# Filling a block-diagonal matmul operand by DMA instead of by masked copies, in a gated delta-rule transformer block

## The chip, the core and the metric

The kernel runs on one core of one Trainium2 chip. The metric is device time in microseconds (us) of one execution, as the median of several runs. The engines are PE (TensorE, matrix products; PEld is its weight load), DVE (VectorE), ACT (ScalarE), POOL (GpSimd) and SP (SyncE, which here only issues DMA transfers). Each engine runs its own instructions strictly in order and waits on semaphores.

## What is computed

The input is x of shape [16, 512, 256] in f32. It passes a pre-norm block of gated delta-rule attention with 16 heads of width 16, a GELU feed-forward layer, a layer norm with a last linear map, and residuals. Cut to what matters here:

```python
def _step(Sm, inputs):                    # scan over 512 positions, state Sm: [b, h, 16, 16]
    q_t, k_t, v_t, beta_t = inputs
    Sk = jnp.einsum('bhde,bhe->bhd', Sm, k_t)
    delta = v_t - Sk
    Sm = Sm + beta_t[..., None] * jnp.einsum('bhd,bhe->bhde', delta, k_t)
    o_t = jnp.einsum('bhde,bhe->bhd', Sm, q_t)
    return (Sm, o_t)
...
h = rmsnorm(x, ln1_scale); h = gdn_attention(h, ...); x = h + residual
h = rmsnorm(x, ln2_scale); h = gelu(h @ w1 + b1) @ w2 + b2; return h + residual
...
x = x + attn_block(layernorm(x)); x = x + ffn(layernorm(x))
```

## The kernel before

The 512 positions are cut into 16 chunks of C = 32. Inside a chunk the recurrence is solved in closed form: with the Gram matrix of the chunk's keys and beta, a triangular 32 x 32 matrix T is inverted for each of the 256 pairs of batch row and head (a pair is called a lane). Then U = T R, where R is the values minus what the old state gives for the keys; U updates the state and gives the outputs. Numbers that need more than f16 are split in a high and a low f16 part (z = 0, 1), and a product is three matmuls (`mm3`, line 270): high by high, high by low, low by high. So all matmuls of these steps stand under line 270 in the profile, and are told apart by their tiles.

Three stages of three chunks are interleaved by hand in one order per engine (`pe_chunk`, `act_chunk`, `dve_chunk`, `pool_chunk`, with SP's loop): stage A of chunk c+1 (norms, projections, Gram matrices), the recurrence of chunk c, and stage D of chunk c-1 and c-2 (output projection, feed-forward, store). Chunks 2 to 13 run in a hardware loop of two chunks a turn.

The inversion for chunk c+1 is done by POOL (`pool_inverse`, lines 1192 to 1211): 31 steps of one product (line 1207, into `prod`) and one subtraction (line 1211), on f32 operands of 62 to 512 elements a partition. It starts when DVE has turned the Gram matrices (`dve_lanes`, line 929), and runs while the other engines work on the recurrence of chunk c. The buffer `regI` holds four parts: `al`, `tl`, `gram` and, before the change, `tt`.

The recurrence of a chunk goes so. DVE turns T into lanes (`dve_t_turn`, line 935, into `tf`, which shares `kk`), ACT writes T's high half to `tt` (`act_t`, line 643), DVE the low half (`dve_t`, line 943), each in two instructions of half the lanes. The 16 batch rows are worked in four quarters r = 0 to 3, and for each r:

- `tblk` (128 partitions; z, 16 units, 4 quadrants, 32 columns) is T's block-diagonal operand: 128 x 128 blocks with four 32 x 32 matrices on the diagonal. ACT fills its high half (`act_t_blocks`, line 649) and DVE its low half (`dve_t_blocks`, line 949), each by four instructions of 512 elements a partition, one for each quadrant q: the whole of the quarter's `tt`, times a column `quad_col[:, q]` that is one on the partitions of quadrant q and zero elsewhere. So the zeros off the diagonal are written anew each time, and there is one buffer.
- PE forms U (`pe_u`, 48 matmuls `ps<-rr,tblk`), which waits for both halves of `tblk`, for R (`r_ready`) and for the U blocks of the quarter before (`ublk_ready`).
- ACT and DVE split U (`act_u` line 659, `dve_u` line 983), and DVE writes the masked `ub` (line 989, four instructions).
- PE updates the state (48 matmuls `ps<-uc,kjb`, then `ds_done`) and the outputs (48 matmuls `ps<-pt,ub`), `pe_s_and_o`; both wait for `ub`.
- Between these DVE prepares the next quarter: the transposed and masked keys `kjb` (`dve_kj`, lines 973 and 977, which wait for `ds_done` since they overwrite `kjb`), the low part of the outputs (line 996), R of a later quarter (lines 958, 961, 966) and the masked state `sblk` (line 916).

DVE ends the chunk's recurrence with the last `ub` and the scaled inputs of chunk c+2 (`dve_norm3`, line 825), and PE then turns these (`pe_turn`, line 302), which starts the next chunk's projections.

Of the kernel before, what the change touches and what calls it, by code (L numbers as in the profile page):

```python
# [13 lines left out]
C = 32  # L14
# [89 lines left out]
def gated_delta_block(nc, A):  # L104
    x, out = A["L0_attn_x"], A["out"]
    ctx = ExitStack()
    with ctx:
# [55 lines left out]
        tt = regI[:, 3 * part:4 * part].bitcast(F16).rearrange("p (z l i) -> p z l i", z=2, i=C)  # L163
# [10 lines left out]
        tblk = sb("tblk", [P, 2, UN, Q4, C], F16)  # L174
# [41 lines left out]
        th_split, tl_split = sem("th_split"), sem("tl_split")  # L216

        sh_ready, sblk_ready, ksqs_done = sem("sh_ready"), sem("sblk_ready"), sem("ksqs_done")
        rj_ready, rh_ready, r_ready = sem("rj_ready"), sem("rh_ready"), sem("r_ready")
        thi_ready, tlo_ready = sem("thi_ready"), sem("tlo_ready")  # L220
# [45 lines left out]
        def mm3(out_, lh, rh, first, last=True, skip=False):  # L266

            passes = ((0, 0), (0, 1), (1, 0))
            for n, (a, b) in enumerate(passes):
                ins = nc.tensor.matmul(out_, lh(a), rh(b), start=first and n == 0,  # L270
                                       stop=last and n == 2, skip_group_check=skip)
            return ins

# [100 lines left out]
        def pe_u(pe, c, r):  # L374

            pe.wait_ge(thi_ready, c * G4 + r + 1)
            pe.wait_ge(tlo_ready, c * G4 + r + 1)
            pe.wait_ge(r_ready, c * G4 + r + 1)
            pe.wait_ge(ublk_ready, c * G4 + r)
            for b in range(BG):  # L380
                for g in range(KT):
                    for hh in range(HH):
                        u = (b * KT + g) * HH + hh
                        ins = mm3(ubank[:, u * E:(u + 1) * E],
                                  lambda z: tblk[:, z, u, :, :].rearrange("p q i -> p (q i)"),
                                  lambda z: rr16[:, z, r % 2, b * KT + g, hh * E:(hh + 1) * E], True)
# [252 lines left out]
        def act_t(act, c):  # L639
            for h in range(LQ):  # L640
                act.wait_ge(t_turned, c * LQ + h + 1)
                ls = slice(h * lanes_of, (h + 1) * lanes_of)
                nc.scalar.activation(tt[:, 0, ls, :], tf[:, ls, :], ACT.Copy).then_inc(th_split, 1)
# [70 lines left out]
        def act_chunk(act, c, k, t=True, a=True, d=True, o=True):  # L714
# [57 lines left out]
            act_t_blocks(act, c, 3)  # L772
# [165 lines left out]
        def dve_t(dve, c):  # L938
            for h in range(LQ):
# [3 lines left out]
                V.tensor_tensor(tt[:, 1, ls, :], tf[:, ls, :], tt[:, 0, ls, :], ALU.subtract).then_inc(tl_split, 1)  # L943
# [124 lines left out]
        def dve_chunk(dve, c, k, t=True, a=True, d=True, o=True):  # L1068
# [55 lines left out]
            dve_t_blocks(dve, c, 0)  # L1124
            dve_s_blocks(dve, c, 2)
            dve_u(dve, c, 0)
            dve_t_blocks(dve, c, 1)
# [3 lines left out]
            dve_t_blocks(dve, c, 2)  # L1131
# [8 lines left out]
            dve_t_blocks(dve, c, 3)  # L1140
# [108 lines left out]
        def _(sp):  # L1249
# [23 lines left out]

# [171 lines left out]
        def _(dve):  # L1445
# [41 lines left out]
            dve_lanes(dve, 0)  # L1487
            dve_norm1(dve, 1)
# [57 lines left out]
```

## Time and profile before

| what | value |
|---|---|
| time, median of 3 runs | 2193.43 us (2191.71 to 2197.46) |
| the profiled execution's own time | 2193.16 us |
| its span, from the first to the last instruction | 2191.4 us |
| busy DVE, PE, POOL, ACT | 84%, 62%, 54%, 41% of the span |
| mean granted TensorE clock | 0.757 of full speed |

The profile is of one execution. Its rows below give times in us from the span's start unless they say ns. A busy share is a mean over stages with different limits, so a stage has to be read by itself, with what each engine waited for.

### The profile page before, as it was taken

Reading aid. Unit: us, or ns where it says so; the run is one execution under the profiler, and the core shown is the slowest. Engines: PE = TensorE matmul, PEld = TensorE weight load, DVE = VectorE, ACT = ScalarE, POOL = GpSimd, SP = SyncE. Lnnn points to the kernel's source line nnn. Section 1 sums busy time; section 2 is a strip of 40 time slices with the busy share of each in tenths; the row PEclk is TensorE's granted clock in tenths of the full one; section 3 lists DMA queues with packets and bytes.
Section 4 is the critical chain, followed back from the end, with each engine's and each line's share of the span. In section 5 each row is a group of like instructions: output and inputs, shape, how many; then the busy total and the mean of one; then the engine's idle time right before and its main releaser. Section 6 shows DMA issues by size and latency. Waiting matters only on the chain.

```text
span 2191.4 us, 45305 instructions
## 1 busy us (share of the span) xinstructions
PE 1355.9 (62%) x17829; PEld 1021.5 (47%) x17829; DVE 1833.9 (84%) x3192; ACT 893.7 (41%) x1836; POOL 1183.9 (54%) x1211
## 2 busy tenths in 40 slices
PE   3423757565675855757566685756668575565686
PEld 2322545444454544445444464544455454444464
DVE  5699797988979798897978979798897989889562
ACT  3322534435353352535335253443535345253343
POOL 2669283663918457192754918367391745829300
PEclk8655868778686777878677696877868688796788
DMA  4000001001010000101001010000101000000000
GB/s 104 10 0 1 11 1 30 1 1 30 1 31 1 11 20 2 30 2 30 2 2 30 2 30 1 22 11 1 29 2 31 1 6 25 1 20 2 20 10 12
DMA packets 33415, 31.81 MB, mean 15 GB/s; under 512 B 5923, under 2 KB 32933, under 8 KB 33189
## 3 DMA queue, kind: packets, MB, share of 16 engines
q1 hardware_dynamic: 33188, 28.75, 5.1%
q8 instruction: 148, 2.42, 0.4%
q14 instruction: 79, 0.64, 0.1%
HBM read 20.34 MB, written 8.39 MB: 13 GB/s over the span
## 4 chain that ended last, share of the span: by engine, by line
DVE 38%; POOL 21%; issue 18%; PE 17%; ACT 5%; SPq 0%; DVEq 0%; POOLq 0%; DMA 0%; ACTq 0%
PE ps L270 14%; POOL regI L1211 9%; POOL prod L1207 9%; DVE tblk L949 5%; DVE kjb L977 5%; DVE ub L989 4%; DVE sblk L916 3%; DVE kblk L889 3%; DVE kqm L883 3%; DVE kk L935 3%; DVE regI L929 2%; DVE kj L973 1%; POOL regI L1192 1%; ACT tblk L649 1%; DVE ptmp L899 1%
## 5 line engine op out<-in xcount | busy, mean ns | idle before, releaser
L1211 POOL TENSOR_TENSOR regI<-regI,prod 128x62 f32<-128x62 f32 (+15 forms) x496 | 465.2, 938 | 38.9
L1207 POOL TENSOR_TENSOR prod<-regI 128x62 f32<-128x62 f32 (+15 forms) x496 | 441.1, 889 | 38.9
L1166 POOL TENSOR_TENSOR pt<-ptmp,pt 128x512 f16<-128x512 f32 x60 | 77.2, 1286 | 534.6 <-ACT pt L629 534.6
L270 PE MATMUL ps<-rr,tblk 128*128 128x16 f16 x3072 | 91.1, 174 | 375.3 <-issue 199.0
L270 PE MATMUL ps<-w,gg 128*128 128x256 f16 x1536 | 277.1, 358 | 0.0
L270 PEld LDWEIGHTS ps<-rr,tblk 128*128 128x128 f16 x3072 | 87.0, 104 | 385.2 <-issue 377.6
L270 PE MATMUL ps<-hd,w 128*128 128x256 f16 x1536 | 244.4, 329 | 2.4 <-DVE hd L1025 2.0
L655 ACT ACTIVATE rr<-rj 128x256 f16<-128x256 f32 x64 | 26.8, 418 | 509.0 <-DVE rj L961 508.2
L949 DVE TENSOR_SCALAR tblk<-regI,quad_col 128x512 f16<-128x512 f16 x256 | 224.3, 935 | 0.0
L270 PEld LDWEIGHTS ps<-w,gg 128*128 128x128 f16 x1536 | 185.8, 126 | 79.2 <-issue 22.2
L270 PEld LDWEIGHTS ps<-hd,w 128*128 128x128 f16 x1536 | 176.1, 118 | 48.9 <-DVE hd L1025 2.4
L989 DVE TENSOR_SCALAR ub<-uc,quad_col 128x512 f16<-128x512 f16 x256 | 192.3, 811 | 6.9
L1173 POOL TENSOR_TENSOR gg<-ge,gg 128x512 f16<-128x512 f32 x64 | 82.3, 1286 | 205.8 <-ACT gg L706 205.8
L270 PE MATMUL ps<-kqm,kblk 128*128 128x128 f16 x1536 | 115.5, 242 | 121.7 <-DVE ptmp L899 84.6
L977 DVE TENSOR_SCALAR kjb<-kj,quad_col 128x512 f16<-128x512 f16 x256 | 179.4, 761 | 2.3
L270 PEld LDWEIGHTS ps<-kqm,kblk 128*128 128x128 f16 x1536 | 104.9, 110 | 135.3 <-DVE kblk L889 69.0
L649 ACT ACTIVATE tblk<-regI,quad_col 128x512 f16<-128x512 f16 x256 | 163.3, 716 | 0.0
L270 PE MATMUL ps<-hf,wqkv 128*128 128x512 f16 x576 | 145.6, 407 | 14.7 <-issue 8.3
L704 ACT ACTIVATE ge<-ps,b_cols 128x256 f32<-128x256 f32 x256 | 122.6, 479 | 71.6 <-PE ps L270 71.3
L270 PE MATMUL ps<-uc,kjb 128*128 128x16 f16 x3072 | 89.3, 171 | 88.8 <-DVE ub L989 88.8
L270 PE MATMUL ps<-kq,sblk 128*128 128x64 f16 x1536 | 71.1, 213 | 105.1 <-DVE of L996 63.4
L916 DVE TENSOR_TENSOR sblk<-st,head_mask 128x1024 f16<-128x1024 f16 x128 | 135.1, 1095 | 1.1
(150 smaller groups left out, 2871.5 us busy)
## 6 DMA issues: line engine op xcount, KB each, us to landing
xa<-in_L_attn_x_dram SPq DMA_DIRECT2D x64, 128.0 KB, 2.8
xd<-in_L_attn_x_dram SPq DMA_DIRECT2D x64, 128.0 KB, 2.6
out_dram<-xd SPq DMA_DIRECT2D x64, 128.0 KB, 2.3
regI<-in_L_attn_w_dram SPq DMA_DIRECT2D x2, 1024.0 KB
regI<-in_L_attn_wk_dram SPq DMA_DIRECT2D x1, 256.0 KB
regI<-in_L_attn_wq_dram SPq DMA_DIRECT2D x1, 256.0 KB
regI<-in_L_attn_wv_dram SPq DMA_DIRECT2D x1, 256.0 KB
regI<-in_L_ffn_weight_dram SPq DMA_DIRECT2D x1, 256.0 KB
```

What stands on the lines that cost most here:

```text
L270: ins = nc.tensor.matmul(out_, lh(a), rh(b), start=first and n == 0, stop=last and n == 2, skip_group_check=skip)
L649: ins = nc.scalar.activation(tblk[:, 0, :, q, :], tt[:, 0, r * UN:(r + 1) * UN, :], ACT.Copy, scale=quad_col[:, q:q + 1])
L704: nc.scalar.activation(ge[:, m2 % 2, j, :], rd.bank(n)[:, j * HN:(j + 1) * HN], ACT.Gelu_apprx_tanh, bias=b1_cols[:, m:m + 1])
L883: V.tensor_scalar(kqm[:, r % 2, z, :, hh, :, :].rearrange("p (g b) w t -> p w g b t", g=KT), src, par_col[:, hh:hh + 1], None, ALU.mult)
L916: ins = V.tensor_tensor(sblk[:, z, :, :].rearrange("p u (h d) -> p u h d", d=E), src.unsqueeze(2).to_broadcast([P, BG * KT, 2 * Q4, E]), h ...
L949: ins = V.tensor_scalar(tblk[:, 1, :, q, :], tt[:, 1, r * UN:(r + 1) * UN, :], quad_col[:, q:q + 1], None, ALU.mult)
L977: V.tensor_scalar(kjb_diag[:, :, :, q * C:q * C + E], kj[:, :, :, :].rearrange("p z u (h e) -> p h (z u) e", h=HH), quad_col[:, q:q + 1], ...
L989: ins = V.tensor_scalar(ub_diag[:, :, :, q * C:q * C + E], src, quad_col[:, q:q + 1], None, ALU.mult)
L1166: nc.gpsimd.tensor_tensor(p_part(1, k, r), ptmp[:, :, :, :], p_part(0, k, r), ALU.subtract).then_inc(p_ready, 1)
L1173: nc.gpsimd.tensor_tensor(gg[:, 1, ms2, :], ge[:, m2 % 2, :, :], gg[:, 0, ms2, :], ALU.subtract).then_inc(gl_ready[0], 1)
L1207: g.tensor_tensor(tmp, al[:, j + 1:C, :, j:j + 1].to_broadcast(shape), tl[:, j:j + 1, :, 0:cols].to_broadcast(shape), ALU.mult).then_inc(p ...
L1211: last = g.tensor_tensor(dst, dst, tmp, ALU.subtract)
```

## The change

`tblk` becomes two buffers, one for even and one for odd quarters. Both are set to zero once, in the setup (two memsets on DVE). After that only the diagonal blocks are written: for each quarter SP issues four DMA transfers, one for each quadrant q, that copy the quarter's `tt` (both halves) from the 32 partitions of the quadrant into the diagonal place on the same partitions. On each partition a transfer moves 32 runs (2 halves, 16 units) of 32 f16 elements, 64 bytes. The masked copies on ACT and DVE go. `tt` moves into the place of `gram`, laid out by quarter, and the second buffer takes the old place of `tt`. So there are new waits: `act_t` waits until DVE has read chunk c+1's Gram matrices (`lanes_ready`), `act_gram` waits until the transfers have read `tt`, PE's U waits for the transfers' semaphore, and SP waits for `tl_split` (T's low half is there) and for `u_filled` (the U that read this buffer two quarters ago is done).

```diff
-        tt = regI[:, 3 * part:4 * part].bitcast(F16).rearrange("p (z l i) -> p z l i", z=2, i=C)
+        tt = regI[:, 2 * part:3 * part].bitcast(F16).rearrange("p (r z l i) -> p z r l i", r=G4, z=2, i=C)
+        tblk = [sb("tblk0", [P, 2, UN, Q4, C], F16)[:, :, :, :, :],
+                regI[:, 3 * part:4 * part].bitcast(F16).rearrange("p (z u q i) -> p z u q i", z=2, q=Q4, i=C)]
...
+        def sp_t_blocks(sp, c):
+            for r in range(G4):
+                sp.wait_ge(tl_split, c * LQ + r // RH + 1)
+                sp.sem_inc(sp_passed, 1)
+                sp.wait_ge(u_filled, floor0(c * G4 + r - 1))
+                for q in range(Q4):
+                    hp = slice(q * C, (q + 1) * C)
+                    sp.dma_start(tblk[r % 2][hp, :, :, q, :].rearrange("p z u i -> p (z u) i"),
+                                 tt[hp, :, r, :, :].rearrange("p z u i -> p (z u) i")).then_inc(tb_loaded[r % 2], 16)
...
         def pe_u(pe, c, r):
-            pe.wait_ge(thi_ready, c * G4 + r + 1)
-            pe.wait_ge(tlo_ready, c * G4 + r + 1)
+            pe.wait_ge(tb_loaded[r % 2], (c * RH + r // 2 + 1) * 16 * Q4)
...
         def act_gram(act, a, r):
             act.wait_ge(lanes_ready, a)
+            for i in range(2):
+                act.wait_ge(tb_loaded[i], floor0(a - 1) * RH * 16 * Q4)
...
         def act_t(act, c):
             for h in range(LQ):
                 act.wait_ge(t_turned, c * LQ + h + 1)
+                act.wait_ge(lanes_ready, last_lanes(c))
...
-        def act_t_blocks(act, c, r):
-            act.wait_ge(u_filled, c * G4 + r)
-            act.wait_ge(th_split, c * LQ + r // RH + 1)
-            for q in range(Q4):
-                ins = nc.scalar.activation(tblk[:, 0, :, q, :], tt[:, 0, r * UN:(r + 1) * UN, :], ACT.Copy,
-                                           scale=quad_col[:, q:q + 1])
-            ins.then_inc(thi_ready, 1)
...
-        def dve_t_blocks(dve, c, r):
-            dve.wait_ge(u_filled, c * G4 + r)
-            dve.wait_ge(tl_split, c * LQ + r // RH + 1)
-            for q in range(Q4):
-                ins = V.tensor_scalar(tblk[:, 1, :, q, :], tt[:, 1, r * UN:(r + 1) * UN, :], quad_col[:, q:q + 1],
-                                      None, ALU.mult)
-            ins.then_inc(tlo_ready, 1)
...
                     sp_load_a(sp, c + 2)
+                    sp_t_blocks(sp, c)
...
             dve_lanes(dve, 0)
+            dve.wait_ge(setup_low, 1)
+            for t in tblk:
+                ins = V.memset(t.rearrange("p z u q i -> p (z u q i)"), 0.0)
+            ins.then_inc(tblk_clear, 1)
```

How the order of instructions moves is seen on two engines. The first is DVE in the middle of a chunk, from the low half of T (`regI<-kk,regI`) to R of quarter 2; the pattern is the same in each chunk. Before, it stood so:

```order
L943 TENSOR_TENSOR regI<-kk,regI 128x1024 x2
L949 TENSOR_SCALAR tblk<-regI,quad_col 128x16x32 x4
L916 TENSOR_TENSOR sblk<-st,head_mask 128x1024 x2
L983 TENSOR_TENSOR uc<-ps,uc 128x256
L989 TENSOR_SCALAR ub<-uc,quad_col 128x2x16x16 x4
L949 TENSOR_SCALAR tblk<-regI,quad_col 128x16x32 x4
L973 STREAM_TRANSPOSE kj<-kq 128x256 x2
L977 TENSOR_SCALAR kjb<-kj,quad_col 128x2x16x16 x4
L996 TENSOR_TENSOR of<-ps,of 128x256
L983 TENSOR_TENSOR uc<-ps,uc 128x256
L989 TENSOR_SCALAR ub<-uc,quad_col 128x2x16x16 x4
L949 TENSOR_SCALAR tblk<-regI,quad_col 128x16x32 x4
```

With the change the same place on DVE reads so, with its own line numbers:

```order
L951 TENSOR_TENSOR regI<-kk,regI 128x2x512 x2
L923 TENSOR_TENSOR sblk<-st,head_mask 128x1024 x2
L984 TENSOR_TENSOR uc<-ps,uc 128x256
L990 TENSOR_SCALAR ub<-uc,quad_col 128x2x16x16 x4
L974 STREAM_TRANSPOSE kj<-kq 128x256 x2
L978 TENSOR_SCALAR kjb<-kj,quad_col 128x2x16x16 x4
L997 TENSOR_TENSOR of<-ps,of 128x256
L984 TENSOR_TENSOR uc<-ps,uc 128x256
L990 TENSOR_SCALAR ub<-uc,quad_col 128x2x16x16 x4
L959 TENSOR_TENSOR rf<-vf,ps 128x256
L962 STREAM_TRANSPOSE rj<-rf 128x256
```

The groups of four that wrote `tblk` are gone, and the transposes into `kj` now stand directly behind the masked `ub`.

The second place is SP in the hardware loop, from the last load of a chunk to the wait that opens the next chunk's store; in square brackets stand the semaphores that a row waits for. Before:

```order
L278 DMA xa<-in_L_attn_x_dram 32x4x256
L278 ISA
L278 DMA xa<-in_L_attn_x_dram 32x4x256
L285 ISA
L288 ISA [waits d_dve_read1,d_dve_read0]
```

With the change (`regI` is here the second buffer, as the target, and `tt`, as the source):

```order
L294 DMA xa<-in_L_attn_x_dram 32x4x256
L282 ISA
L284 ISA [waits tl_split]
L287 DMA tblk<-regI 32x32x32 [waits u_filled]
L287 DMA tblk<-regI 32x32x32 x3
L287 DMA regI<-regI 32x32x32 [waits tl_split,u_filled]
L287 DMA regI<-regI 32x32x32 x3
L282 REGISTER_ALU
L284 REGISTER_ALU [waits tl_split]
L287 DMA tblk<-regI 32x32x32 [waits u_filled]
L287 DMA tblk<-regI 32x32x32 x3
L284 REGISTER_ALU [waits tl_split]
```

Sixteen transfers of a chunk stand behind its loads and ahead of the next chunk's store, in four groups, each behind waits of its own.

## Rows read from the trace of the kernel before

**Rows 1.** The page's first part: busy time, share of the span, instructions.
```profile
span 2191.4 us, 45305 instructions
PE 1355.9 (62%) x17829; PEld 1021.5 (47%) x17829; DVE 1833.9 (84%) x3192; ACT 893.7 (41%) x1836; POOL 1183.9 (54%) x1211
```

**Rows 2.** The page's chain that ended last: shares of the span by engine.
```profile
DVE 38%; POOL 21%; issue 18%; PE 17%; ACT 5%; SPq 0%; DVEq 0%; POOLq 0%; DMA 0%; ACTq 0%
```

**Rows 3.** Window of chunk 7: length, busy PE, PEld, DVE, ACT, POOL, clock, DMA share, GB/s.
```profile
1053.93:1186.57 132.64, 84.84 (x1109) 64.10 (x1107) 113.27 (x200) 54.95 (x114) 73.68 (x74) 0.74 0.05 14
```

**Rows 4.** Timeline, DVE, chunk 7: start, duration, instructions [idle before <- what ended it].
```profile
1063.81 2.35 DVE L943 TENSOR_TENSOR regI<-kk,regI 128x1024 f16<-128x1024 f32 x2
1066.08 1.48 DVE L949 TENSOR_SCALAR tblk<-regI,quad_col 128x512 f16<-128x512 f16 x4
...
1069.54 0.42 DVE L983 TENSOR_TENSOR uc<-ps,uc 128x256 f16<-128x256 f32 x1 [0.49 <-ACT uc L659]
...
1072.95 3.61 DVE L949 TENSOR_SCALAR tblk<-regI,quad_col 128x512 f16<-128x512 f16 x4
...
1085.02 4.84 DVE L949 TENSOR_SCALAR tblk<-regI,quad_col 128x512 f16<-128x512 f16 x4
...
1106.33 4.70 DVE L949 TENSOR_SCALAR tblk<-regI,quad_col 128x512 f16<-128x512 f16 x4
...
1122.43 3.02 DVE L977 TENSOR_SCALAR kjb<-kj,quad_col 128x512 f16<-128x512 f16 x4
...
1126.22 1.73 DVE L989 TENSOR_SCALAR ub<-uc,quad_col 128x512 f16<-128x512 f16 x4
...
1128.27 1.38 DVE L825 TENSOR_SCALAR xa<-xa,mv,rr 128x256 f32<-128x256 f32 x4
```

**Rows 5.** Timeline, POOL, the inversion running beside chunk 7.
```profile
1086.20 1.07 POOL L1207 TENSOR_TENSOR prod<-regI 128x480 f32<-128x480 f32 x1
...
1117.22 1.01 POOL L1211 TENSOR_TENSOR regI<-regI,prod 128x384 f32<-128x384 f32 x1
...
1127.88 0.32 POOL L1211 TENSOR_TENSOR regI<-regI,prod 128x62 f32<-128x62 f32 x1
1166.74 1.15 POOL L1166 TENSOR_TENSOR pt<-ptmp,pt 128x512 f16<-128x512 f32 x1 [38.54 <-ACT pt L629]
```

**Rows 6.** Timeline, PE, chunk 7: U of quarter 0, state of quarter 0, the turn.
```profile
1067.66 1.43 PE L270 MATMUL ps<-rr,tblk 128*128 128x16 f16 x48 [12.84 <-issue]
...
1073.09 1.45 PE L270 MATMUL ps<-uc,kjb 128*128 128x16 f16 x48 [1.43 <-DVE ub L989]
...
1130.59 1.95 PE L302 MATMUL ps<-ident,xa 128*128 128x128 f32 x8
```

**Rows 7.** Instructions that fill the operand, DVE's line: count, duration ns min/median/max.
```profile
L949 DVE TENSOR_SCALAR tblk<-regI,quad_col x256: 340/1010/1385, 163.5 to 2106.8; 128x512 f16<-128x512 f16 x128
```

**Rows 8.** Timeline, SP, chunk 7: four transfers issued.
```profile
1159.91 1.98 SPq L282 DMA_DIRECT2D xd<-in_L_attn_x_dram  x4
```

**Rows 9.** DMA, 1160.5 to 1166 us: packets, MB, share of 16 engines; issue, KB, landing.
```profile
q1 hardware_dynamic: 1147, 1.05, 66.5%
...
xd<-in_L_attn_x_dram SPq DMA_DIRECT2D x3, 128.0 KB, 2.4
```

**Rows 10.** DMA, 7.0 to 7.25 us, in the setup's loads.
```profile
DMA packets 419, 0.01 MB, mean 24 GB/s; under 512 B 418, under 2 KB 419, under 8 KB 419
...
q1 hardware_dynamic: 419, 0.01, 96.1%
```

**Rows 11.** DMA, 7.25 to 8.25 us, the same loads' end.
```profile
q1 hardware_dynamic: 482, 0.00, 23.9%
```

**Rows 12.** A memset in the setup on DVE: duration ns.
```profile
L1448 DVE MEMSET ub<- x1: 1778/1778/1778, 3.8 to 3.8; 128x2064 uint32 x1
```

**Rows 13.** Timeline, DVE, the last chunk, which has no inversion beside it.
```profile
2082.78 2.36 DVE L943 TENSOR_TENSOR regI<-kk,regI 128x1024 f16<-128x1024 f32 x2 [0.59 <-ACT regI L643]
2085.06 1.14 DVE L949 TENSOR_SCALAR tblk<-regI,quad_col 128x512 f16<-128x512 f16 x4
```

More of the change, by code:

```diff
@@ L173, in gated_delta_block @@
         kj = sb("kj", [P, 2, BG * KT, C], F16)
-        tblk = sb("tblk", [P, 2, UN, Q4, C], F16)
         bw = 2 * BG * KT * P
@@ L216, in gated_delta_block @@
         th_split, tl_split = sem("th_split"), sem("tl_split")
+        tb_loaded = [sem("tb_loaded0"), sem("tb_loaded1")]
+        tblk_clear, sp_passed = sem("tblk_clear"), sem("sp_passed")
         sh_ready, sblk_ready, ksqs_done = sem("sh_ready"), sem("sblk_ready"), sem("ksqs_done")
         rj_ready, rh_ready, r_ready = sem("rj_ready"), sem("rh_ready"), sem("r_ready")
-        thi_ready, tlo_ready = sem("thi_ready"), sem("tlo_ready")
         u_filled, uh_ready, ublk_ready = sem("u_filled"), sem("uh_ready"), sem("ublk_ready")
@@ L272, in mm3, with last_lanes @@
             return ins
+        def last_lanes(c):
+            return capped(c + 2, CHUNKS)
+        def sp_t_blocks(sp, c):
[7 more added lines that the diff above has]
+                                 tt[hp, :, r, :, :].rearrange("p z u i -> p (z u) i")).then_inc(tb_loaded[r % 2], 16)
         def sp_load_a(sp, c, first=False):
@@ L384, in pe_u @@
                         ins = mm3(ubank[:, u * E:(u + 1) * E],
-                                  lambda z: tblk[:, z, u, :, :].rearrange("p q i -> p (q i)"),
+                                  lambda z: tblk[r % 2][:, z, u, :, :].rearrange("p q i -> p (q i)"),
                                   lambda z: rr16[:, z, r % 2, b * KT + g, hh * E:(hh + 1) * E], True)
@@ L641, in act_t @@
                 act.wait_ge(t_turned, c * LQ + h + 1)
+                act.wait_ge(lanes_ready, last_lanes(c))
                 ls = slice(h * lanes_of, (h + 1) * lanes_of)
-                nc.scalar.activation(tt[:, 0, ls, :], tf[:, ls, :], ACT.Copy).then_inc(th_split, 1)
-        def act_t_blocks(act, c, r):
-            act.wait_ge(u_filled, c * G4 + r)
-            act.wait_ge(th_split, c * LQ + r // RH + 1)
-            for q in range(Q4):
-                ins = nc.scalar.activation(tblk[:, 0, :, q, :], tt[:, 0, r * UN:(r + 1) * UN, :], ACT.Copy,
-                                           scale=quad_col[:, q:q + 1])
-            ins.then_inc(thi_ready, 1)
+                rs = slice(h * RH, (h + 1) * RH)
+                nc.scalar.activation(tt[:, 0, rs, :, :], tf[:, ls, :].rearrange("p (r l) i -> p r l i", r=RH), ACT.Copy).then_inc(th_split, 1)
         def act_r(act, c, r):
@@ L1130, in dve_chunk @@
             dve_u(dve, c, 1)
-            dve_t_blocks(dve, c, 2)
             dve_r(dve, c, k, 2)
@@ L1139, in dve_chunk @@
             dve_u(dve, c, 2)
-            dve_t_blocks(dve, c, 3)
             if d:
@@ L1261, in _ @@
             sp_load_a(sp, 2)
+            sp.wait_ge(tblk_clear, 1)
+            sp_t_blocks(sp, 0)
             sp_load_a(sp, 3)
+            sp_t_blocks(sp, 1)
             with sp.Fori(1, CHUNKS // 2 - 1) as p:
@@ L1272, in _ @@
                     sp_load_d(sp, c, c % 2)
+                    sp_t_blocks(sp, c)
         @block.gpsimd
```

10 lines of the change are left out of this document (3 added, 7 removed).

## The prediction

> **What bounds the kernel now.** I read the page first, to see which engine has no time to spare: DVE is busy for 84% of the span, and no other engine for more than 62% [rows 1]. The chain that ended last agrees, with 38% on DVE; its 21% on POOL is the inversion [rows 2]. So I then took one chunk, chunk 7, and read DVE against the others. From one turning of T to the next it lasts 132.64 us, of which DVE works 113.27 [rows 3]. The reader is to see that DVE runs nearly without gaps through the recurrence, in a fixed order, and that PE's waits end when DVE delivers: U of quarter 0 starts at 1067.66, right behind the four DVE copies that end at 1067.56 [rows 4, 6].
>
> POOL's inversion is not itself late. It ends at 1128.20, and the next thing that POOL does waits 38.54 us for ACT [rows 5]. But it matters in another way. The DVE copy into `tblk` is the same instruction 256 times, and takes 340 ns at best and 1,010 in the median [rows 7]. In the last chunk, with no inversion, four take 1.14 us; beside the inversion four take 3.61, 4.84 and 4.70 [rows 4, 13]. A POOL instruction there takes 1.07 [rows 5]. So beside the inversion a DVE instruction of this kind waits out one POOL instruction, and four of them cost four POOL instructions. That holds for the masked `ub` and `kjb` too, which stay.
>
> **The change, part by part.** The sum is made per chunk, on the times of chunk 7, as how far a point moves against before.
>
> *The transfers.* The first half of T's low part ends at 1063.81 + 2.35/2 = 1064.99 [rows 4]; SP then issues four transfers, about 0.5 us apart [rows 8], each of 32 partitions x 32 runs = 1,024 runs of 64 bytes. A quarter is 4,096 runs. The trace has no such transfer from SBUF to SBUF, so its price is bounded. An x transfer is 128 packets of 1 KB (128 KB), and lands 2.4 us after its issue; its packets took 0.665 x 16 x 5.5 us / 1,147 = 51 ns each, 8 on each engine, 0.4 us [rows 9]. That leaves a fixed part of 2.0. For the runs:
>
> - Low: while the setup's small loads (4-byte columns and 64-byte rows) kept the engines full, a packet took 0.961 x 16 x 250 ns / 419 = 9.2 ns [rows 10]. That is 256 packets on each engine x 9.2 = 2.4 us a quarter.
> - Middle: when those loads ran out, 482 packets came in 1 us with the engines at 23.9%, so the supply set the pace [rows 11]. 4,096 at that pace take 8.5 us. But those transfers had few packets each, so this is only the least that the supply can do.
> - High: 51 ns as for 1 KB, 256 of them: 13 us.
>
> I take 4.5 us, between the first two on a scale of ratios: the runs are like the small packets in size, but nothing shows that the supply can feed 16 engines at 9.2 ns. So quarter 0 lands at 1064.99 + 0.1 for SP's wake-up + 2.0 + 4.5 = 1071.6, and U(0), before at 1067.66, starts 3.9 later. DVE reads it 1.88 later [rows 4, 6] and meanwhile has only `sblk` to do. **+3.9.**
>
> Here a rule speaks against the change. The Trainium skill, page "DMA: Bandwidth & Descriptors", section Specifications, says that transfers below 512 B make the DMA engine read, modify and write; by it a run would be paid like one of 512 B at least, twice over, by an estimate the 13 us above. The small packets of rows 10 don't show that, but they came from HBM.
>
> *Quarter 1.* The 3.61 us of copies go [rows 4]. But behind the masked `ub` now stands `kj`, which waits until PE has used the old keys: 48 matmuls of 1.45 in all [rows 6], with 0.2 for two handovers. The copies had covered this wait. Its own transfers follow those of quarter 0 at once and land 4.5 later, when PE still waits for `ub`. 1.65 - 3.61 = **-1.95**.
>
> *Quarters 2 and 3.* 4.84 and 4.70 us of copies go [rows 4], **-9.5**. Their transfers are issued as soon as U(0) and U(1) are done and land within some 7 us; before, U(0) ended at 1069.09 [rows 6], and DVE came to the places of these copies only at 1085.02 and 1106.33, with R of the quarter still behind them [rows 4]. What comes next on DVE (R, `gelu`, `ub`) finds PE and ACT done.
>
> *What is given back.* 3.9 - 1.95 - 9.5 = -7.6 before the tail. But POOL's train does not move: it starts with DVE's turning, ahead of all this, and ends at 1128.20. Before, the end of the recurrence fell on its short last instructions or behind them: `kjb` of quarter 3 took 3.02, the last `ub` 1.73, the scaling 1.38 [rows 4]. 7.6 us earlier the instructions beside them take 1.01 and somewhat more [rows 5], then fall to 0.32. I put four at 1.1, four at 0.8, four at 0.55: +1.4, +1.5, +0.8. The small ones ahead of them I put at +0.6, and the eight of quarters 0 and 1 that move later in the rising train at +1.0 (estimates from the same rows). **+5.3.** The net is **-2.3 us a chunk**, and the turn for the next chunk (1130.59 [rows 6]) moves by it, one for one, since PE, ACT and DVE go hand to hand from there.
>
> *At nothing.* ACT's 256 copies: ACT is busy 41% and holds 5% of the chain [rows 1, 2]; if DVE didn't wait for PE behind it, nothing would change. `lanes_ready` ahead of T's high half: ACT already waits there for R of quarter 1, which DVE makes after it. `act_gram` waits for transfers that landed most of a chunk ago. On SP the 16 transfers stand ahead of the next store, but SP begins a chunk's x loads at 1159.91 [rows 8], 26 us ahead of the next turning of T at 1186.57 [rows 3], and the store waits for the next chunk anyway; if a quarter's transfers took tens of us, store and loads would be late next.
>
> *Once.* Two memsets of 2,048 words are like the one of 1.78 us [rows 12]: +3.6. The last chunk has no inversion: its U(0) moves from 2086.2 to 2082.78 + 1.18 + 6.6 = 2090.6 [rows 13], +4.4, and gains some 1.4 of its short copies: +3.
>
> *Sum.* The other 15 chunks: 15 x -2.3 = -34.5; with +3.6 and +3 that is -28. The profiled execution took 2193.16, 0.27 below the median of the runs: **2165 us.**
>
> **The rivals.** A change below 0.3%, 6.6 us, is what a measurement of this kernel can hardly tell from none.
>
> *The transfers run at the engines' pace*, 2.4 us a quarter. U(0) moves by 1.8; 1.8 - 11.5 = -9.7, and a tail moved further gives back 5.4: -4.3 a chunk, 15 x -4.3 + 3.6 + 1 = -60: 2133. For it speaks rows 10, against it rows 11.
>
> The same page of the Trainium skill, section "Why small descriptors are slow (HBM only)", has it that transfers within SBUF don't suffer; by that, this rival. No run here shows it yet.
>
> *The gain is eaten up*, at 8.5 us a quarter. U(0) +7.9, before the tail -3.6, given back 2.8: -0.8 a chunk. 15 x -0.8 + 3.6 + 7 is about -1: 2192, no change. Rows 11 speak for it.
>
> *The wait for T becomes the bound: slower.* Place: U(0), and U(1) behind it on the same queue. At 13 us a quarter U(0) moves by 12.4 and U(1) waits a further 2 for its own transfers; 14.4 - 11.5 = +2.9, nothing is given back, +3 a chunk. 15 x 3 + 3.6 + 11 = +60: 2253. It decides from about 9.2 us a quarter (36 ns a run on each engine). Rows 9 speak for it; rows 10, by size the nearer, against it.
>
> **How the numbers follow.** The price of a quarter decides all. Forecast (3.3 to 7.3 us): 0.42. Engines' pace (below 3.3): 0.25. Eaten up (7.3 to 9.2): 0.11. Slower (above): 0.22. So faster by over 0.3% 0.67, within it 0.11, slower 0.22. The likeliest case's own range is 2143 to 2187. The range of 8 in 10 goes from 2130, just under the engines' pace, to 2215, about 10.5 us a quarter; some 0.06 lie below and 0.13 above. The longer end of the slow rival is left out.
>
> **What would show it.** The transfers' landing from their issue, which the issues by line give: about 3.5 us for the first of a quarter, and 5 for the last if I am right. U(0) some 14 us behind T's turning became 17 to 18. The copies' 224 us go from DVE's busy time, but it falls by less, some 140, as the last `kjb`, `ub` and scaling get longer per instruction. A gap on DVE ahead of `kj` of quarter 1. The distance from one T to the next 2 to 3 us shorter. Wrong would be: landings above 9 us; R or U of quarters 2 and 3 waiting for transfers; the tail's instructions as short as before, which would leave the time near 2090 to 2110; or SP's loads late.

## The result

The changed kernel takes 2112.14 us in the median of 4 runs (2110.28 to 2119.04); the kernel before, timed beside it, took 2194.68 (2191.71 to 2197.46). The ratio is 0.963, with a 95% interval of 0.9604 to 0.9655. The direction was forecast, the size was not: the range began at 2130. The profiled execution of the changed kernel took 2112.32 us, and its span is 2110.6, that is 80.8 less than before [rows 1].

The page of the changed kernel first: busy time of each engine with its share of the span and its instructions, then the chain that ended last, by engine, and the transfers that the change issues (KB of each, median us from issue to landing).

```profile
PE 1346.3 (64%) x17829; PEld 1013.7 (48%) x17829; DVE 1683.7 (80%) x2938; ACT 740.6 (35%) x1580; POOL 1180.0 (56%) x1211
...
DVE 33%; POOL 28%; issue 18%; PE 14%; ACT 4%; SPq 1%; DMA 1%; DVEq 0%; POOLq 0%; ACTq 0%
...
tblk<-regI SPq DMA_DIRECT2D x128, 64.0 KB, 2.4
regI<-regI SPq DMA_DIRECT2D x128, 64.0 KB, 2.4
```

DVE lost 254 instructions (256 copies went, two memsets came) and 150.2 us of busy time; ACT lost its 256 copies and 153.1. The chain holds less of DVE than before, 33% against 38%, and more of POOL, 28% against 21% [rows 2]. The transfers land 2.4 us behind their issue, whereas the prediction looked for 3.5 to 5.

Now chunk 7 again, from one turning of T to the next, and then its three parts: up to T's first low half, from there to PE's turn, and from the turn to the next T (columns as in [rows 3]).

```profile
1017.89:1143.40 125.51, 83.07 (x1110) 62.86 (x1109) 103.48 (x184) 45.23 (x98) 73.50 (x74) 0.77 0.12 23
1017.89:1028.95 11.06, 1.28 (x6) 0.60 (x4) 10.54 (x10) 2.31 (x3) 5.12 (x2) 0.65 0.00 0
1028.95:1089.46 60.51, 39.51 (x736) 31.87 (x737) 50.21 (x77) 11.12 (x28) 55.94 (x60) 0.67 0.15 19
1089.46:1143.40 53.94, 42.28 (x375) 30.39 (x371) 42.73 (x100) 31.79 (x67) 12.44 (x13) 0.91 0.12 32
```

The kernel before, cut at the same three places, has:

```profile
1053.93:1064.99 11.06, 0.89 (x5) 0.30 (x2) 10.54 (x10) 4.39 (x7) 5.13 (x2) 0.50 0.00 0
1064.99:1130.59 65.60, 39.91 (x736) 32.31 (x737) 60.65 (x94) 18.66 (x41) 58.28 (x65) 0.66 0.01 2
1130.59:1186.57 55.98, 44.04 (x375) 31.48 (x371) 42.07 (x98) 31.89 (x67) 10.27 (x8) 0.90 0.11 30
```

The first part is the same to 0.01 us. The second is 5.09 shorter: the gain is in the recurrence, where DVE's busy time fell by 10.4. In the third, where DVE, ACT and PE do what they did before (and the end of POOL's inversion now falls), single chunks differ by some us in both kernels, so means are needed. For the points of the prediction I took from both traces the distance from T's turning, as a mean over chunks 1 to 13:

| us behind T's turning | before | after | moved |
|---|---|---|---|
| U of quarter 0 starts | 13.76 | 15.92 | +2.16 |
| `ub` of quarter 0 ends | 19.13 | 21.50 | +2.37 |
| `kj` of quarter 1 starts | 22.58 | 23.01 | +0.43 |
| `ub` of quarter 1 ends | 31.20 | 32.08 | +0.88 |
| R of quarter 2 (line 961 before, 962 after) | 36.32 | 32.44 | -3.88 |
| `ub` of quarter 2 ends | 52.51 | 48.64 | -3.87 |
| R of quarter 3 | 61.17 | 52.89 | -8.28 |
| last `ub` ends | 74.06 | 68.97 | -5.09 |
| PE's turn | 76.67 | 71.61 | -5.06 |
| next turning of T | 130.02 | 124.74 | -5.28 |

From the first turning of T to the last, over all 15 distances, it makes 1925.6 us before and 1843.7 after, -81.9. Ahead of the first T 1.1 us are lost; behind the last T both kernels take 114.5. That is the 80.8.

These rows of DVE's timeline in chunk 7 answer to those of [rows 4]:

```profile
1027.78 2.35 DVE L951 TENSOR_TENSOR regI<-kk,regI 128x1024 f16<-128x1024 f32 x2
1030.05 1.30 DVE L923 TENSOR_TENSOR sblk<-st,head_mask 128x1024 f16<-128x1024 f16 x2
1035.71 0.42 DVE L984 TENSOR_TENSOR uc<-ps,uc 128x256 f16<-128x256 f32 x1 [4.36 <-ACT uc L670]
1036.24 3.13 DVE L990 TENSOR_SCALAR ub<-uc,quad_col 128x512 f16<-128x512 f16 x4
1040.91 0.77 DVE L974 STREAM_TRANSPOSE kj<-kq 128x256 f16<-128x256 f16 x2 [1.54 <-PE ps L272]
...
1079.13 3.48 DVE L978 TENSOR_SCALAR kjb<-kj,quad_col 128x512 f16<-128x512 f16 x4
...
1083.38 3.45 DVE L990 TENSOR_SCALAR ub<-uc,quad_col 128x512 f16<-128x512 f16 x4
...
1087.53 2.65 DVE L832 TENSOR_SCALAR xa<-xa,mv,rr 128x256 f32<-128x256 f32 x4
```

DVE now has two gaps: 4.36 us until U of quarter 0 is there, where before it waited 0.49 [rows 4], and 1.54 until PE has used the old keys. At the end of the chunk the last `kjb`, `ub` and scaling take 3.48, 3.45 and 2.65 us against 3.02, 1.73 and 1.38 [rows 4]: they got longer, as the prediction's give-back has it. How much of that reaches the turn is told further down.

SP's and PE's timelines in the same chunk, with SP's four groups of transfers, then U and state of quarter 0, and the turn:

```profile
1029.28 2.74 SPq L287 DMA_DIRECT2D tblk<-regI  x4
1032.13 2.75 SPq L287 DMA_DIRECT2D regI<-regI  x4
1035.29 3.64 SPq L287 DMA_DIRECT2D tblk<-regI  x4
1043.47 2.73 SPq L287 DMA_DIRECT2D regI<-regI  x4
```

```profile
1033.81 1.45 PE L272 MATMUL ps<-rr,tblk 128*128 128x16 f16 x48 [14.64 <-DMA tblk<-regI]
...
1039.43 1.45 PE L272 MATMUL ps<-uc,kjb 128*128 128x16 f16 x48 [1.60 <-DVE ub L990]
...
1089.46 1.90 PE L318 MATMUL ps<-ident,xa 128*128 128x128 f32 x8
```

The first half of T's low part ends at 1027.78 + 2.35/2 = 1028.95, and U(0) starts 4.86 later, where the prediction had 6.6. Of these, 0.33 pass until SP issues, the four issues take 2.74, 0.69 each, and 1.79 more pass until U starts; 0.33 and 1.79 together, 2.1, stand where the prediction had 0.1 and 2.0. PE's wait for transfers is only that of quarter 0: over the whole run PE waited for them 16 times, once a chunk.

### The profile page after: what moved, and what is told of

It reads as the page before. It is cut to its first block, busy times and chain, and to the rows that moved or that the text cites. A ratio compares the mean times of both kernels' runs of the same rounds, so it can differ in the third digit from the quotient of the medians.

```text
span 2110.6 us, 45115 instructions
## 1 busy us (share of the span) xinstructions
PE 1346.3 (64%) x17829; PEld 1013.7 (48%) x17829; DVE 1683.7 (80%) x2938; ACT 740.6 (35%) x1580; POOL 1180.0 (56%) x1211
## 4 chain that ended last, share of the span: by engine, by line
DVE 33%; POOL 28%; issue 18%; PE 14%; ACT 4%; SPq 1%; DMA 1%; DVEq 0%; POOLq 0%; ACTq 0%
POOL regI L1208 12%; PE ps L272 12%; POOL prod L1204 12%; DVE ub L990 4%; DVE kjb L978 4%; DVE sblk L923 3%; DVE kblk L896 3%; DVE kk L942 3%; DVE kqm L890 3%; DVE regI L936 2%; POOL regI L1189 2%; DVE ptmp L906 1%; DVE kj L974 1%; DVE rr L967 1%; DMA tblk<-regI 1%
## 5 line engine op out<-in xcount | busy, mean ns | idle before, releaser
L1208 POOL TENSOR_TENSOR regI<-regI,prod 128x62 f32<-128x62 f32 (+15 forms) x496 | 461.9, 931 | 38.9
L1204 POOL TENSOR_TENSOR prod<-regI 128x62 f32<-128x62 f32 (+15 forms) x496 | 434.5, 876 | 38.9
L990 DVE TENSOR_SCALAR ub<-uc,quad_col 128x512 f16<-128x512 f16 x256 | 222.1, 927 | 6.9
L978 DVE TENSOR_SCALAR kjb<-kj,quad_col 128x512 f16<-128x512 f16 x256 | 189.9, 802 | 2.3
L272 PE MATMUL ps<-rr,tblk 128*128 128x16 f16 x1536 | 45.2, 172 | 226.3 <-DMA tblk<-regI 225.4
L272 PEld LDWEIGHTS ps<-uc,kjb 128*128 128x128 f16 x3072 | 85.3, 99 | 154.1 <-DVE ub L990 153.5
L272 PEld LDWEIGHTS ps<-rr,tblk 128*128 128x128 f16 x1536 | 42.6, 100 | 234.8 <-DMA tblk<-regI 232.7
L923 DVE TENSOR_TENSOR sblk<-st,head_mask 128x1024 f16<-128x1024 f16 x128 | 130.7, 1061 | 1.1
L678 ACT ACTIVATE of<-ps 128x256 f16<-128x256 f32 x64 | 24.3, 380 | 301.2 <-PE ps L272 301.2
```

Of the source, the lines that this page charges most:

```text
L923: ins = V.tensor_tensor(sblk[:, z, :, :].rearrange("p u (h d) -> p u h d", d=E), src.unsqueeze(2).to_broadcast([P, BG * KT, 2 * Q4, E]), h ...
L978: V.tensor_scalar(kjb_diag[:, :, :, q * C:q * C + E], kj[:, :, :, :].rearrange("p z u (h e) -> p h (z u) e", h=HH), quad_col[:, q:q + 1], ...
L990: ins = V.tensor_scalar(ub_diag[:, :, :, q * C:q * C + E], src, quad_col[:, q:q + 1], None, ALU.mult)
L1204: g.tensor_tensor(tmp, al[:, j + 1:C, :, j:j + 1].to_broadcast(shape), tl[:, j:j + 1, :, 0:cols].to_broadcast(shape), ALU.mult).then_inc(p ...
L1208: last = g.tensor_tensor(dst, dst, tmp, ALU.subtract)
```

## The experiments

Each was timed beside the kernel before. Diffs are against the changed kernel where nothing else is said. "Theory 1" in the expectations is mine: DVE's copies beside POOL's inversion were on the path, and nothing else of the change matters. For each profiled run the points of the table above, again as means over chunks 1 to 13:

| | median us | U(0) | R of quarter 3 | turn | next T |
|---|---|---|---|---|---|
| before | 2194.68 | 13.76 | 61.17 | 76.67 | 130.02 |
| after | 2112.14 | 15.92 | 52.89 | 71.61 | 124.74 |
| DVE's copies alone by DMA | 2112.76 | 15.47 | 51.93 | 70.32 | 124.47 |
| ACT's copies alone by DMA | 2194.50 | 13.91 | 61.26 | 76.69 | 129.99 |
| before, without the inversion | 1749.39 | 13.66 | 37.12 | 49.72 | 101.94 |
| after, without the inversion | 1774.44 | 15.98 | 38.92 | 51.52 | 103.70 |
| quarter 1's transfers first | 2158.32 | 18.78 | 56.38 | 73.97 | 127.63 |
| quarter 0's over two queues | 2123.61 | 16.05 | 52.92 | 71.64 | 125.61 |
| one buffer | 2114.98 | 15.86 | 52.95 | 71.68 | 125.30 |
| one buffer, T split earlier | 2083.59 | 9.46 | 46.34 | 65.76 | 122.06 |

### DVE's copies alone by DMA

Only the low half goes by transfer; ACT copies the high half as before, now into two buffers.

```diff
-                    sp.dma_start(tblk[r % 2][hp, :, :, q, :].rearrange("p z u i -> p (z u) i"),
-                                 tt[hp, :, r, :, :].rearrange("p z u i -> p (z u) i")).then_inc(tb_loaded[r % 2], 16)
+                    sp.dma_start(tblk[r % 2][hp, 1, :, q, :], tt[hp, 1, r, :, :]).then_inc(tb_loaded[r % 2], 16)
...
+            for q in range(Q4):
+                ins = nc.scalar.activation(tblk[r % 2][:, 0, :, q, :], tt[:, 0, r, :, :], ACT.Copy,
+                                           scale=quad_col[:, q:q + 1])
```

> Only the low half of the operand is filled by DMA (512 runs in a transfer instead of 1,024); ACT's masked copies of the high half stand where they stood before. Theory 1 (the gain is DVE's twelve copies beside the inversion, less the wait for U of quarter 0, less what the tail gives back): at least the whole gain of the change, 2095 to 2115 us, and U of quarter 0 up to 1 us earlier than with the change if a transfer's issue gets shorter with fewer runs. Rival (ACT's copies held PE too, so that relieving ACT is part of the gain): about 2130 to 2150 us.

Measured: 2112.76 us (2111.07 to 2117.41), ratio 0.9641 (0.9625 to 0.9657). That is the whole gain: relieving ACT of 153 us as well adds nothing to it. The two runs are not alike at every point, though. Here the turn comes 1.29 us earlier than in the changed kernel, and the distance from T to T is only 0.27 shorter; 0.3 of it goes where the second half of PE's turn waits for DVE's scaling, in 11 of chunks 1 to 13, and where the rest goes no run tells. A transfer here has half the runs, 512. Its landing fell from 2.4 to 2.0 us, but SP's issue hardly moved, as SP's timeline of the same chunk shows:

```profile
1029.87 2.62 SPq L288 DMA_DIRECT2D tblk<-regI  x4
1032.61 2.60 SPq L288 DMA_DIRECT2D regI<-regI  x4
```

### ACT's copies alone by DMA

The other half of the change: the high half by transfer, DVE's masked copies stay. The diff is against the kernel before.

```diff
-                ins = nc.scalar.activation(tblk[:, 0, :, q, :], tt[:, 0, r * UN:(r + 1) * UN, :], ACT.Copy,
-                                           scale=quad_col[:, q:q + 1])
...
+                sp.wait_ge(th_split, c * LQ + r // RH + 1)
...
+                    sp.dma_start(tblk[r % 2][hp, 0, :, q, :], tt[hp, 0, r, :, :]).then_inc(tb_loaded[r % 2], 16)
```

> Only the high half is filled by DMA, from ACT's part alone and so from an earlier point; DVE's masked copies of the low half stand where they stood. Two buffers as in the change. Theory 1: nothing is gained, 2188 to 2200 us, since DVE's copies are as before and end later than the transfers land. Rival (relief of ACT, or two buffers instead of one, is part of the gain): 2140 to 2180 us.

Measured: 2194.50 us over 10 runs (2188.63 to 2196.70), ratio 1.0002 (0.9991 to 1.0013): nothing, and every point of the chunk stands within 0.15 us of before. With the run above this settles which half of the change counts: DVE's.

### Both kernels without POOL's inversion

The edit is the same in both; 30 of the 31 steps are left out.

```diff
-            for j in range(C - 1):
+            for j in range(C - 2, C - 1):
```

> The kernel before, with POOL's inversion cut from 31 steps to its last one, so that T is wrong: a measure of the time without POOL beside the recurrence. Theory 1: DVE's copies fall from 3.6 to 4.8 us for four to about 1.2, and the time to 1850 to 1950 us. It is read against the next run.

> The changed kernel with the same cut of POOL's inversion (T is wrong). Theory 1 (what the change saves is copies that each wait out a POOL instruction): without POOL the change is worth little, between 10 us faster and 30 us slower than the kernel before with the same cut, as in the last chunk of both traces, which took the same 114.5 us. Rival (the number of copies taken from DVE counts, whatever runs on POOL): 40 us or more faster than the kernel before with the same cut.

Measured: 1749.39 us (1745.20 to 1753.10) for the kernel before, and 1774.44 (1773.49 to 1775.60) for the changed one. Without POOL at work beside it the same change **loses 25 us**: the sign turns. The group of DVE's copies in the kernel before, in this run (duration ns min/median/max):

```profile
L949 DVE TENSOR_SCALAR tblk<-regI,quad_col x256: 337/348/473, 140.1 to 1663.4; 128x512 f16<-128x512 f16 x128
```

The reader is to set it against [rows 7]: the least is nearly the same (337 and 340), but the median falls from 1,010 to 348 and the longest from 1,385 to 473. Two thirds of what the profile shows for the median copy were waiting. What it waits for shows in the kernel before, where one copy and one POOL instruction of chunk 7 stand side by side:

```profile
1086.19 1.22 DVE L949 TENSOR_SCALAR tblk<-regI,quad_col 128x512 f16<-128x512 f16 x1
1086.20 1.07 POOL L1207 TENSOR_TENSOR prod<-regI 128x480 f32<-128x480 f32 x1
```

They start together, and the copy ends 0.15 us behind POOL's instruction. This is not this pair's alone: 180 of the 256 copies take over 0.6 us, and every one of them ends between 0.145 and 0.153 us behind the end of a POOL instruction. The Trainium skill, page "SBUF — State Buffer", section "Who interferes with whom", has it that a `tensor_scalar` in a two-port mode and a GpSimd instruction exclude each other for a whole instruction; by that, one copy waits out one POOL instruction, and the trace agrees with it in these 180 ends; which mode the copies run in, the trace does not show. With four copies at 0.35 = 1.4 us a quarter, removing them gained only 0.15 ahead of R of quarter 2 (from `ub` of quarter 1, 1.65 to 1.50) and 0.38 ahead of that of quarter 3 (4.32 to 3.94), while U(0) still came 2.32 later. R of quarter 2 waits for PE there with the copies and without them, as DVE's timelines of chunk 7 show, the kernel before first:

```profile
858.58 0.42 DVE L958 TENSOR_TENSOR rf<-vf,ps 128x256 f32<-128x256 f32 x1 [0.93 <-PE ps L270]
...
874.11 0.42 DVE L959 TENSOR_TENSOR rf<-vf,ps 128x256 f32<-128x256 f32 x1 [0.35 <-PE ps L272]
```

So ahead of quarter 2 the short copies stood in a wait that is there anyway.

### Quarter 1's transfers first

```diff
-            for r in range(G4):
+            for r in (1, 0, 2, 3):
```

> The changed kernel, but SP issues the four transfers of quarter 1 ahead of those of quarter 0, so that U of quarter 0 starts some 2.7 us later (18.6 us behind the turning of T instead of 15.9) and nothing else changes. Theory 1 (beside the inversion a copy of DVE costs one POOL instruction, so what moves later meets a shorter tail and gets part back): the turn of the next chunk moves by 1.0 to 2.0 us, the time to 2126 to 2146 us. Rival (a wait for the transfers goes through to the end in full): 2.7 a chunk, 2154 to 2160 us. Rival (hidden): 2112.

Measured: 2158.32 us (2157.58 to 2159.28), ratio 0.9829 (0.9811 to 0.9847). U(0) moved by 2.86. This is a direct measure of what a quarter's four transfers cost when they stand ahead of another: 2.86 us, not 4.5. But of these 2.86 the turn kept 2.36 and the distance from T to T 2.89. I had expected the tail to take up more of it, and it gave back only a third: R of quarter 3 is 3.49 late, the last `ub` 2.35. The alternative that I had set against it, nearly all passed on, was right.

### Quarter 0's transfers over two queues

ACT issues two of the four, so that both pairs leave at the same time.

```diff
-                for q in range(Q4):
+                for q in range(2 if r == 0 else Q4):
...
+            for q in range(2, Q4):
+                hp = slice(q * C, (q + 1) * C)
+                act.dma_start(tblk[0][hp, :, :, q, :].rearrange("p z u i -> p (z u) i"),
+                              tt[hp, :, 0, :, :].rearrange("p z u i -> p (z u) i")).then_inc(tb_loaded[0], 16)
```

> The changed kernel, but ACT issues two of the four transfers of quarter 0 beside SP's two. If issue (0.69 us a transfer on SP) sets the landing, U of quarter 0 starts 1.3 us earlier, and by theory 1 the turn moves by 0.4 to 0.9: 2098 to 2107 us. If the engines' or the descriptors' pace sets it, U starts where it did and the time is 2112, or longer by what ACT's issues delay.

Measured: 2123.61 us (2112.99 to 2128.10), ratio 0.9655 (0.9624 to 0.9686). U(0) starts at 16.05, no earlier, and the expectation that SP's issue alone sets the landing falls. The DMA view says why. First the changed kernel, 1030.5 to 1034 us, while quarter 0's and then quarter 1's transfers are issued (packets, MB, share of 16 engines):

```profile
q1 hardware_dynamic: 5121, 0.32, 77.4%
```

Then this experiment, 1035.5 to 1039 us, the same place; its second row is ACT's queue, and the last two are landings:

```profile
q1 hardware_dynamic: 3751, 0.24, 65.3%
q10 hardware_dynamic: 2038, 0.13, 34.9%
issues: line engine op xcount, KB each, median us to landing
regI<-regI SPq DMA_DIRECT2D x4, 64.0 KB, 3.1
tblk<-regI ACTq DMA_DIRECT2D x1, 64.0 KB, 3.6
```

With one queue the engines are 77.4% busy, 0.774 x 16 x 3.5 us / 5,121 = 8.5 ns a run. With two they are full (65.3% and 34.9%), and the packets that they move in 3.5 us grow only from 5,121 to 5,789. SP, rid of two transfers, sends quarter 1's sooner, and these share the engines with what is left of quarter 0. So one queue's issue and the engines lie close together for a quarter: 4 x 0.69 = 2.75 us against 4,096 x 8.5 ns / 16 = 2.2. The Trainium skill, page "DMA: Bandwidth & Descriptors", section "Issuing engines are not separate DMA queues", has it that a second issuing engine saves only the time of the issue, since all share the 16 engines; the trace agrees, with U(0) at 16.05 against 15.92. No run held quarter 1's transfers back, so what a second queue does for quarter 0 alone is not shown. The turn stands where it did (71.64 against 71.61); the median is 11 us longer than the changed kernel's all the same. In the profiled execution, the longest of the four, the span is 15.8 us longer, and nearly all of it lies behind the turn (0.84 a chunk) and in the last chunk (3.0); no run here gives the cause.

### One buffer

The change's second buffer is left out, `tt` stays in its own place, and SP waits for U of the quarter before instead of two quarters ago. The wait for the transfers moves from `act_gram` to `act_t`.

```diff
-        tt = regI[:, 2 * part:3 * part].bitcast(F16).rearrange("p (r z l i) -> p z r l i", r=G4, z=2, i=C)
-        tblk = [sb("tblk0", [P, 2, UN, Q4, C], F16)[:, :, :, :, :],
-                regI[:, 3 * part:4 * part].bitcast(F16).rearrange("p (z u q i) -> p z u q i", z=2, q=Q4, i=C)]
+        tt = regI[:, 3 * part:4 * part].bitcast(F16).rearrange("p (r z l i) -> p z r l i", r=G4, z=2, i=C)
+        tblk = [sb("tblk0", [P, 2, UN, Q4, C], F16)[:, :, :, :, :]] * 2
...
-                sp.wait_ge(u_filled, floor0(c * G4 + r - 1))
+                sp.wait_ge(u_filled, c * G4 + r)
...
-                act.wait_ge(lanes_ready, last_lanes(c))
```

> The changed kernel with one buffer for the operand instead of two, and the compact T in a place of its own, so that the waits of ACT on the lanes and on the transfers go too; SP waits for the U before. Theory 1 (the second buffer hides nothing, since a quarter's transfers have over 5 us from the U before to the next): 2108 to 2118 us. Rival (the second buffer carries part of the gain): 2130 to 2160 us, with U of quarters 1 to 3 waiting for transfers.

Measured: 2114.98 us (2107.74 to 2123.09), ratio 0.9621 (0.9589 to 0.9653), and up to PE's turn the points of the chunk stand within 0.1 us of the changed kernel's. The next T is 0.56 later in the mean; the profiled execution was the longest of the four, and the medians differ by less than the spread of the runs. The second buffer hides nothing, and the waits for `lanes_ready` that it brought cost nothing that these runs could tell.

### One buffer, T split ahead of the inversion's start

Since one buffer leaves `tt` in its own place, T's split no longer has to wait until DVE has read the Gram matrices. So `dve_t` is moved ahead of their turning (`dve_lanes`), and ACT's R of quarter 1 behind T's high half. The diff shows what this adds to the edit of one buffer.

```diff
+            act_t(act, c)
             act_r(act, c, 1)
-            act_t(act, c)
...
+            dve_t(dve, c)
             if a:
                 dve_lanes(dve, n)
             dve_r(dve, c, k, 1)
             dve_r_low(dve, c, 1)
-            dve_t(dve, c)
```

> As the run with one buffer, and T's split (high on ACT, low on DVE) moved ahead of DVE's turning of the Gram matrices, that is ahead of POOL's start, and ahead of R of quarter 1. U of quarter 0 starts some 9.5 us behind the turning of T instead of 15.9, DVE reads it some 4 us earlier, and POOL starts 2.3 us later, for which it has over 30 us to spare. Theory 1: the tail gives back more than half of it, the turn moves by 1 to 3 us, 2070 to 2100 us. Rival (a wait for T goes through in full): 4 us a chunk, 2050 us or less.

Measured: 2083.59 us (2068.18 to 2094.28), ratio 0.9505 (0.9469 to 0.9541). It beats both kernels. The profiled execution, from which the points of the table come, is the shortest of the four, 2068.18. In it U(0) comes 6.46 earlier than in the changed kernel and the turn 5.85, but the next T only 2.68. PE's timeline at the turn of chunk 7 shows a part of the rest:

```profile
1060.71 1.44 PE L271 MATMUL ps<-pt,ub 128*128 128x32 f16 x48
1062.57 1.11 PE L317 MATMUL ps<-ident,xa 128*128 128x128 f32 x4 [0.42 <-DVE xa L830]
1064.31 1.11 PE L317 MATMUL ps<-ident,xa 128*128 128x128 f32 x4 [0.62 <-DVE xa L830]
```

The turn now waits for DVE's scaling, which it does in none of chunks 1 to 13 of the changed kernel, and its two halves end at 1064.31 + 1.11 - 1062.57 = 2.85 us instead of 1.90. The scaling is late because it still lies beside the inversion, of which here some 9 us are left at the turn. PE's granted clock behind it is lower too, 0.89 for 1062.6 to 1119.8 against 0.91 in the changed kernel; how much of the remaining 2 us that is, no run here shows.

## Why the prediction was wrong

**What bounds the kernel: right.** DVE's copies were on the path and POOL made them long. The two runs without the inversion and the run with DVE's copies alone show it, and the 180 copies that end with a POOL instruction show how. The change is worth 82 us with the inversion and -25 without. POOL's train did not move, as forecast: it ends 74.3 us behind T's turning before and 73.9 after, in the mean of chunks 1 to 13.

**The transfers' price: the step that failed.** The text took 4.5 us a quarter, "between the first two on a scale of ratios", and so U(0) +3.9. Measured are four issues of 0.69 us, 2.86 by the run that puts one quarter ahead of another, and U(0) +2.16. The bound from [rows 10], 9.2 ns a run on each engine, was nearly the value: 8.5. The supply of [rows 11], 482 packets in 1 us, was no price of a long transfer. The prediction said itself that those were transfers of few packets, and weighed them all the same. The fixed part of 2.0 us from [rows 9] held. What the text left out of the price is SP's issue, which it named as 0.5 us a transfer [rows 8] and then did not count: 4 x 0.69 = 2.75 is the measured price of 2.86 but for 0.1, with the engines' 2.2 not far below. With half the runs in each transfer (DVE's copies alone by DMA) four issues still take 2.62, and U(0) starts only 0.45 earlier. Against +3.9 for U(0) the difference is 1.7 us, 26 us over 15 chunks. The rule on transfers below 512 B, from the Trainium skill's page "DMA: Bandwidth & Descriptors", section Specifications, which by an estimate gave 13 us a quarter, doesn't show here; section "Why small descriptors are slow (HBM only)" of that page, by which transfers within SBUF are spared, agrees with the trace.

**Quarter 1: right.** -1.95 forecast, -1.94 measured from the end of `ub` to the start of `kj`, and the gap ahead of `kj` is there, 1.54 us.

**Quarters 2 and 3: right.** Forecast 4.84 and 4.70; measured -4.76 and -4.41. No R and no U of these quarters waits for a transfer.

**What is given back: too much, and in one place not on the path.** 5.3 us were put in. Measured are 3.19 from R of quarter 3 to the last `ub`, where 3.5 were put in (1.4 for `kjb`, 1.5 for `ub`, 0.6 for the small ones; measured 0.47, 1.72 and 1.0, so the sum is nearer than its parts), and 0.66 in quarters 0 and 1 (+0.21 and +0.45), where 1.0 was put in; in all 3.85. The scaling did get longer, 42.2 us against 23.3 over the run, and the prediction counted 0.8 a chunk for it, but PE's turn does not wait for it: in chunk 7 it starts at 1089.46, before the scaling ends at 1090.18, right behind the outputs' matmuls and 2.6 us behind the last `ub`, as before. The difference is some 1.4 us a chunk, 22 in all, and 0.8 of the 1.4 is the scaling, put on a path that it is not on.

**Once: too much.** The memsets and what goes with them cost 1.1 us ahead of the first T, not 3.6, though each takes 1.77 us on DVE. The last chunk costs nothing, not 3: its U(0) moved by 11.71 - 9.39 = +2.3, but its last `ub` by only +0.1. That is 5.5 us.

The per-chunk sum is thus 2.16 - 1.94 - 4.76 - 4.41 + 3.85 = -5.1 where -2.3 was forecast; with the rest of the chunk, -0.2 in the mean, it gives the 5.28 of the table, and 5.46 as the mean of all 15 distances. So the miss from -28 to -81 is 26 for the transfers, 22 for the give-back and 5.5 for what happens once, less 6 for quarters 2 and 3 (0.37 a chunk too much was forecast), and 5 more from the rest of the chunk, which was forecast at nothing.

**The rivals.** The nearest is *the engines' pace*, at 2.4 us a quarter and U(0) +1.8, which gave 2133. Its price was near; its time was 21 us too high since it too gave back 5.4 a chunk and paid the setup and last chunk. The sign rested, as the prediction said, on the price, and at 2.86 the rivals that end at no change or slower were far off.

**What was to be seen.** U(0) was forecast 17 to 18 us behind T's turning and stands at 15.9; DVE's busy time was to fall by some 140 us and fell by 150; T to T was to get 2 to 3 us shorter and got 5.3. The prediction set 2090 to 2110 us aside for a tail as short as before. The time came out beside that, at 2112, but the tail did get longer, so the time alone would have pointed to the wrong step.

**What stays open.** What the tail gives back for a given move. From R of quarter 3 to the last `ub` it takes 9.98 us without the inversion; with it 12.89 in the kernel before, 14.94 where quarter 1's transfers go first, 16.08 in the changed kernel and 16.24 with the earlier T, where R stands 61.17, 56.38, 52.89 and 46.34 behind T's turning. So the give-back grows as R comes earlier, and from 52.89 on hardly further: by the last `ub` the earlier T has kept 6.39 of 6.55, and it loses 0.54 more by the turn, which there waits for the scaling. These are four places, and no run here moved the tail alone. Single chunks also differ by 4 us in the part behind the turn: in the changed kernel it lasts 57.60 us in chunk 5 and 53.94 in chunk 7, at one mean clock. Part of it may lie in where the clock falls, which is read from two chunks and not tested. The windows of PE's busy time and granted clock in chunk 5 and in chunk 7:

```profile
849.00:853.00 4.00, 3.26 (x24) 2.71 (x22) 3.90 (x9) 1.97 (x4) 0.00 (x0) 0.91 0.00 0
853.00:857.00 4.00, 4.00 (x13) 1.79 (x14) 1.51 (x4) 0.84 (x2) 0.00 (x0) 0.50 0.00 0
...
1117.00:1121.00 4.00, 2.22 (x33) 2.01 (x31) 3.17 (x8) 3.21 (x11) 0.00 (x0) 1.00 0.39 115
1121.00:1125.00 4.00, 2.25 (x22) 2.02 (x21) 4.00 (x14) 3.08 (x6) 0.39 (x1) 0.61 0.58 149
```

In chunk 5 the lower level, 0.50 or 1.2 GHz, falls on the projections, where PE has work in all of 4.00 us; in chunk 7 the clock falls, to 0.61 in the mean of the second window, where PE was busy for 2.22 of the 4.00 us before and is for 2.25. The spread of the runs, up to 26 us for one kernel, may come from this; it isn't shown.

## What to carry to other kernels

Where equal DVE instructions take from 340 to 1,385 ns, see what stands beside the long ones; here each long copy ended with a POOL instruction. Their place counted more than their length: removing the same copies was worth 82 us beside POOL's work and less than nothing without it. Small runs within SBUF were cheap by DMA here, so price them by the issue of their transfers and by the engines' time for a packet under load, and not by the tail of some small loads. A give-back is to be counted only for the instructions that the next engine waits for, so follow the wait before adding a longer instruction to the sum.

## What the runs showed of the hardware

- 64-byte runs from SBUF to SBUF landed 2.4 us behind their issue in transfers of 1,024 runs, at 8.5 ns a run on each of 16 engines.
- SP needed 0.69 us to issue a transfer of 1,024 runs, and 0.65 for one of 512 runs (2.62 for four): the issue goes by the transfer, hardly by the runs. A transfer of 128 packets of 1 KB took 0.5 [rows 8].
- A second issuing queue filled the engines, from 77.4% to full, and moved 13% more packets (5,789 against 5,121), but U(0) started no earlier (16.05 against 15.92), with the first queue sending the next transfers at once.
- Beside POOL's inversion a long DVE copy of 128x512 f16 (over 0.6 us) ended 0.15 us behind the end of a POOL instruction, in 180 of 180 cases.
- POOL lost little to these copies: its inversion's two groups are busy for 461.9 and 434.5 us in the changed kernel, and for 465.2 and 441.1 before, with 256 copies more beside them, 1.1% longer. Beside the copies of quarter 2 in chunk 7 four POOL instructions take 1.09, 1.07, 1.22 and 1.07 us, and in the changed kernel, without copies there, the same four take 1.08, 1.07, 1.22 and 1.14. It did lose to another DVE instruction: POOL's product of 128x510 takes 1.42 us beside DVE's `sblk` (1093.51, before), and 1.12 beside DVE's `kjb` (1057.88, after).
